# Attention probabilities turned by VectorE block transposes and a round trip through DRAM instead of TensorE transposes

### What is the reference?

```python
# x: 32 sequences x 128 tokens x 512; cond: 32 x 1024; 16 heads of 32; all float32
xn = layer_norm(x, norm_w, norm_b)
q  = (xn @ q_w + q_b).reshape(32, 128, 16, 32)
k  = (xn @ k_w + k_b).reshape(32, 128, 16, 32)
v  = ((xn @ v_w + v_b) * mask[:, :, None]).reshape(32, 128, 16, 32)
att = einsum('bnhl,bmhl->bnmh', q, k) + (1 - mask) * -1e6     # softmax over m
y  = einsum('bnmh,bmhl->bnhl', softmax(att, axis=2), v).reshape(32, 128, 512)
scale, shift = split(silu(cond) @ emb_w + emb_b, 2)
h  = layer_norm(y, sb_norm_w, sb_norm_b) * (1 + scale) + shift
out = x + silu(h) @ out_w + out_b
```

### Which lines change?

- The exponentials of slots 0 to 30 are written back over the scores in their banks. VectorE block-transposes each bank into `p_blocks`; one store puts the 1 MB into DRAM and four loads bring it back to `p_turns`, turned. Weighing reads `p_turns` with a view of four pieces of 32 columns. `probs` and `probsT` as buffers of their own are gone; slot 31 keeps the TensorE transposes.
- The scores of slot s + 1 wait until the four banks of slot s have been block-transposed, not only until the exponentials are done.
- The modulation of moved tiles goes from VectorE to ScalarE.
- The orders in a slot are new on every engine: TensorE projects q and k together ahead of the weighing and splits the output projection 6 + 6 around the transposes of y; the loads of turned z, y and probabilities are issued at the start of the following slot.

```diff
@@ -106,8 +106,14 @@
         k_T = sb("k_T", [P, GT])
         neg_max = sb("neg_max", [P, 2, HPT * GB])
         exp_sum = sb("exp_sum", [P, 2, HPT * GB])
-        probs = [sb(f"probs{h}", [P, GT]) for h in range(HPT)]
-        probsT = [sb(f"probsT{h}", [P, GT]) for h in range(HPT)]
+        p_blocks = sb("p_blocks", [P, HPT * GT])
+        p_turns = sb("p_turns", [P, HPT * GT])
+        p_dram = nc.dram_tensor("p_dram", [P, HPT * GT], F32)
+        probs = [p_blocks[:, h * GT:(h + 1) * GT] for h in range(HPT)]
+        last_probsT = [v[0][:, h, :] for h in range(HPT)]
         yT = sb("yT", [P, GT])
         rsum = sb("rsum", [P, HPT * GB])
...
@@ -213,6 +220,20 @@
                 if n >= GB:
                     sp.wait_ge(stored[n % GB], 16 * (n // GB))
                 sp.dma_start(res[:, n % GB, :], x[n]).then_inc(res_in[n % GB], 16)
+            def put_probs(s):
+                sp.wait_ge(probs_blocked, HPT * (s + 1))
+                if s > 0:
+                    sp.wait_ge(p_moved, 64 * s)
+                sp.dma_start(p_dram[:, :], p_blocks[:, :]).then_inc(p_put, 16)
+            def move_probs(s):
+                if s > 0:
+                    sp.wait_ge(av_done, s)
+                sp.wait_ge(p_put, 16 * (s + 1))
+                for c in range(HPT):
+                    sp.dma_start(p_turns[HD * c:HD * (c + 1), :].rearrange("p (a e) -> p a e", a=GB),
+                                 p_dram[:, :].rearrange("(a i) (c e) -> c i a e", a=GB, c=HPT)[c]).then_inc(p_moved, 16)
             def store(n):
...
@@ -263,6 +284,12 @@
             load_x(2 * GB)
             for s in range(SEQS + 3):
+                if within(s - 1) and s - 1 < LAST:
+                    move_probs(s - 1)
+                if 0 <= s - 5 < SEQS - GB:
+                    move_z2(s - 5)
+                if ZD <= s + 6 < SEQS:
+                    move_z(s + 6)
                 if s == 2:
...
@@ -276,16 +303,14 @@
                     load_mask_parts(s // KT + 1)
                 if GB <= s - 3 < SEQS:
                     load_res(s - 3)
+                if s < LAST:
+                    put_probs(s)
                 if s - 6 >= 0:
                     store(s - 6)
                 if 0 <= s - 4 < SEQS - GB:
                     put_z2(s - 4)
                 if ZD <= s + 7 < SEQS:
                     put_z(s + 7)
-                if 0 <= s - 4 < SEQS - GB:
-                    move_z2(s - 4)
-                if ZD <= s + 7 < SEQS:
-                    move_z(s + 7)
             for n in range(SEQS - GB + 1, SEQS):
...
@@ -352,7 +377,7 @@
                 pe.wait_ge(q_kept, s + 1)
                 pe.wait_ge(k_kept, s + 1)
                 if s > 0:
-                    pe.wait_ge(exp_done, HPT * s)
+                    pe.wait_ge(probs_blocked, HPT * s)
                 for b in range(GB):
                     cols = slice(b * TOK, (b + 1) * TOK)
...
@@ -370,23 +395,28 @@
                               tile_position=(HD * h, 0), skip_group_check=True)
                 last.then_inc(score_done, 1)
-            def turn_probs(s, h):
-                pe.wait_ge(exp_done, HPT * s + h + 1)
+            def turn_last_probs(h, bank):
+                pe.wait_ge(exp_done, HPT * LAST + h + 1)
                 for b in range(GB):
                     cols = slice(b * P, (b + 1) * P)
-                    last = nc.tensor.transpose(bank_t[:, cols], probs[h][:, cols], ident[:, :])
+                    last = nc.tensor.transpose(bank[:, cols], probs[h][:, cols], ident[:, :])
                 last.then_inc(probs_turned, 1)
             def weigh(s):
                 g, t = s // KT, s % KT
                 if t == 0:
                     pe.wait_ge(v_masked, GB * (g + 1))
-                pe.wait_ge(probsT_done, HPT * (s + 1))
+                if s < LAST:
+                    pe.wait_ge(p_moved, 64 * (s + 1))
+                else:
+                    pe.wait_ge(probsT_done, HPT)
+                turned = p_turns[:, :].rearrange("p (a h b n) -> p h b a n", a=GB, h=HPT, b=GB)
                 for b in range(GB):
                     cols = slice(b * P, (b + 1) * P)
                     for h in range(HPT):
-                        last = mm(bank_y[HD * h:HD * (h + 1), cols], v[g % 2][:, b, t * P + HD * h:t * P + HD * (h + 1)],
-                                  probsT[h][:, cols], start=True, stop=True, tile_position=(0, HD * h))
+                        moving = turned[:, h, b, :, :] if s < LAST else last_probsT[h][:, cols].rearrange("p (a n) -> p a n", a=GB)
+                        last = mm(bank_y[HD * h:HD * (h + 1), cols].rearrange("p (a n) -> p a n", a=GB),
+                                  v[g % 2][:, b, t * P + HD * h:t * P + HD * (h + 1)], moving, start=True, stop=True, tile_position=(0, HD * h))
                 last.then_inc(av_done, 1)
...
@@ -467,9 +497,9 @@
                     project_v(3, bank_b)
                     pe.wait_ge(cond_halved, 1)
                     turn_z(GB, bank_t)
-                if within(s - 1):
-                    pe.wait_ge(probsT_done, HPT * s - 1)
-                    turn_probs(s - 1, 3)
+                if s + 5 < ZD:
+                    pe.wait_ge(zT_done, s + 5)
+                    turn_z(s + 5, bank_t)
                 if within(s + 1):
                     if s == 0:
@@ -481,53 +511,38 @@
                     if (s + 1) % KT == 0:
                         pe.wait_ge(zT_done, s + 5)
                     project("q", s + 1)
+                    pe.wait_ge(v_added, min(s + 4, SEQS))
+                    project("k", s + 1)
+                if s == LAST:
+                    pe.wait_ge(out_added, s - 6)
+                    project_out(s - 6, bank_a)
+                    turn_last_probs(0, bank_t)
+                    pe.wait_ge(k_kept, SEQS)
+                    turn_last_probs(1, bank_b)
+                    turn_last_probs(2, score[0])
                 if within(s - 1):
                     if s >= 2:
                         pe.wait_ge(y_done, s - 1)
                     weigh(s - 1)
-                if s + 5 < ZD:
-                    pe.wait_ge(probsT_done, HPT * s) if s > 0 else pe.wait_ge(zT_done, GB + 1)
-                    turn_z(s + 5, bank_t)
-                if within(s + 1):
-                    pe.wait_ge(v_added, min(s + 4, SEQS))
-                    project("k", s + 1, 0, 4)
-                if within(s - 1):
-                    turn_y(s - 1)
-                if within(s + 1):
-                    project("k", s + 1, 4, 4)
-                if within(s):
-                    if s + 5 < ZD:
-                        pe.wait_ge(zT_done, s + 6)
-                    else:
-                        pe.wait_ge(probsT_done, HPT * s)
-                    turn_probs(s, 0)
-                if within(s + 1):
-                    project("k", s + 1, 8, 4)
-                if within(s - 6):
+                if s == LAST:
+                    turn_last_probs(3, score[1])
+                if within(s - 6) and s != LAST:
                     if within(s + 1):
                         pe.wait_ge(q_kept, s + 2)
-                    elif s == SEQS - 1:
-                        pe.wait_ge(out_added, s - 6)
                     else:
                         pe.wait_ge(out_added, s - 6)
-                    project_out(s - 6, bank_a, 0, 4)
+                    project_out(s - 6, bank_a, 0, 6)
                 if s in (1, 3):
                     pe.wait_ge(q_kept, s + 2)
                     if s == 1:
                         pe.wait_ge(cond_done, 1)
                     embed_parts(s // 2)
-                if within(s):
-                    pe.wait_ge(probsT_done, HPT * s + 1)
-                    turn_probs(s, 1)
-                if within(s - 6):
-                    project_out(s - 6, bank_a, 4, 4)
-                if within(s - 6):
-                    project_out(s - 6, bank_a, 8, 4)
+                if within(s - 1):
+                    turn_y(s - 1)
+                if within(s - 6) and s != LAST:
+                    project_out(s - 6, bank_a, 6, 6)
                 if s in (1, 3):
                     embed_sum(s // 2)
-                if within(s):
-                    pe.wait_ge(probsT_done, HPT * s + 2)
-                    turn_probs(s, 2)
                 if within(s + 4):
...
@@ -573,20 +588,30 @@
             def exponentials(s, h):
                 sc.wait_ge(max_done, HPT * s + h + 1)
+                if s == LAST and h == 0:
+                    sc.wait_ge(p_put, 16 * LAST)
+                into = score[h] if s < LAST else probs[h]
                 for b in range(GB):
                     c = h * GB + b
                     cols = slice(b * P, (b + 1) * P)
-                    last = act_fn(probs[h][:, cols], score[h][:, cols], ACT.Exp, bias=neg_max[:, s % 2, c:c + 1],
+                    last = act_fn(into[:, cols], score[h][:, cols], ACT.Exp, bias=neg_max[:, s % 2, c:c + 1],
                                   accum_out=exp_sum[:, s % 2, c:c + 1])
```

(99 more changed lines are left out.)

### Where does the old version spend its time?

The page is one execution under the profiler, slowest core; times in us unless marked ns, Lnnn a source line. Parts: engine busy times, 40 slices in busy tenths (PEclk is TensorE's granted clock), DMA queues, the critical chain, the costliest instruction groups (busy, mean ns, idle before and its releaser), DMA issues.

```text
span 575.6 us, 12359 instructions
## 1 busy us (share of the span) xinstructions
PE 545.6 (95%) x4515; PEld 425.9 (74%) x4515; DVE 408.3 (71%) x969; ACT 342.7 (60%) x1301; POOL 156.5 (27%) x149
## 2 busy tenths in 40 slices
PE   1999999989999999999999999999999999999677
PEld 1677776777778778777778777777777877787555
DVE  5755666668788777777778777777778665777593
ACT  1715676556666677665556567666556666677531
POOL 3131001123332223333333223323333111312245
PEclk9899999999999999999999999999999999999879
DMA  8641143012333333443333333343332212122313
GB/s 250 241 147 38 36 150 93 19 58 74 108 120 111 111 108 110 129 132 129 100 107 117 120 108 98 127 132 129 110 97 95 86 58 72 42 93 89 111 38 109
DMA packets 53603, 60.46 MB, mean 105 GB/s; under 512 B 5976, under 2 KB 30616, under 8 KB 53544
## 3 DMA queue, kind: packets, MB, share of 16 engines
q1 hardware_dynamic: 53272, 59.57, 31.6%
q0 software_dynamic: 160, 0.07, 0.0%
q10 hardware_dynamic: 112, 0.03, 0.0%
HBM read 38.63 MB, written 21.02 MB: 104 GB/s over the span
## 4 chain that ended last, share of the span: by engine, by line
PE 91%; DVE 4%; ACT 2%; DMA 1%; POOL 1%; issue 1%; ACTq 0%; DVEq 0%
PE bank_b L302 31%; PE bank_a L302 30%; PE bank_t L377 10%; PE score L360 6%; PE bank_y L388 6%; PE bank_y L395 3%; PE score L369 1%; DMA yT<-in_mask_BxS_ff_dram 1%; PE bank_t L339 1%; DVE probsT L815 1%; PE bank_a L449 1%; PE bank_t L302 1%; POOL zT_lo L717 1%; POOL res L713 1%; DVE y L843 1%
## 5 line engine op out<-in xcount | busy, mean ns | idle before, releaser
L579 ACT ACTIVATE probs<-score,neg_max 128x128 f32<-128x128 f32 x512 | 180.3, 381 | 0.0
L579 ACT ACTIVATION_READ_ACCUMULATOR probs<-score,neg_max 128x1 f32 x512 | 113.2, 221 | 0.0
L681 POOL TENSOR_TENSOR rstd<-var,minus_half 128x1 f32<-128x1 f32 (+1 forms) x37 | 27.6, 745 | 236.0 <-DVE var L775 184.7
L377 PE MATMUL bank_t<-ident,probs 128*128 128x128 f32 x512 | 79.2, 277 | 5.0 <-DVE probsT L815 4.3
L810 DVE TENSOR_REDUCE neg_max<-score 128x4 f32<-128x512 f32 x128 | 79.3, 680 | 2.8 <-PE score L369 2.6
L377 PEld LDWEIGHTS bank_t<-ident,probs 128*128 128x128 f32 x512 | 60.2, 140 | 28.2 <-issue 9.3
L686 POOL TENSOR_TENSOR v<-v,mask_tab 128x512 f32<-128x512 f32 x32 | 42.1, 1316 | 129.8 <-DVE v L804 129.8
L585 ACT ACTIVATE probsT<-bank_t 128x512 f32<-128x512 f32 x64 | 38.0, 594 | 63.5 <-PE bank_t L377 63.5
L597 ACT ACTIVATE hT_hi<-late 128x512 fp32r<-128x512 f32 x30 | 19.0, 633 | 88.0 <-DVE late L867 88.0
L815 DVE COPY probsT<-bank_t 128x512 f32<-128x512 f32 x64 | 44.2, 691 | 24.5 <-PE bank_t L377 24.5
L302 PE MATMUL bank_a<-zT_hi,wq_hi 128*128 128x512 f32 x128 | 54.1, 422 | 0.0
(11 more groups left out here) (163 smaller groups left out, 1079.5 us busy)
## 6 DMA issues: line engine op xcount, KB each, us to landing
late<-z_dram SPq DMA_DIRECT2D x152, 64.0 KB, 1.9
z<-in_x_dram SPq DMA_DIRECT2D x32, 256.0 KB, 2.8
res<-in_x_dram SPq DMA_DIRECT2D x32, 256.0 KB, 3.0
out_dram<-res SPq DMA_DIRECT2D x32, 256.0 KB, 2.0
z_dram<-late SPq DMA_DIRECT2D x28, 256.0 KB, 2.0
z_dram<-z_blocks SPq DMA_DIRECT2D x20, 256.0 KB, 2.0
late<-in_L_cond_emb_w_dram SPq DMA_DIRECT2D x2, 2048.0 KB, 8.0
z_turns<-z_dram SPq DMA_DIRECT2D x40, 64.0 KB, 1.9
```

Source lines behind the costliest of these rows:

```text
L377: last = nc.tensor.transpose(bank_t[:, cols], probs[h][:, cols], ident[:, :])
L579: last = act_fn(probs[h][:, cols], score[h][:, cols], ACT.Exp, bias=neg_max[:, s % 2, c:c + 1], accum_out=exp_sum[:, s % 2, c:c + 1])
L681: nc.gpsimd.tensor_tensor(rstd[:, cols], var[:, cols], minus_half[:, cols], ALU.pow).then_inc(rstd_done, count)
```

### What were the times without the change?

| What | Value |
|---|---|
| time, median of 3 | 576.66 us (575.52 to 577.23) |
| profiled execution | 577.51 us, its span 575.6 us, granted TensorE clock 0.988 |
| TensorE busy | 545.6 us, 95% |
| VectorE busy | 408.3 us, 71% |
| ScalarE busy | 342.7 us, 60% |
| GpSimd busy | 156.5 us, 27% |
| DMA | 60.46 MB, mean 105 GB/s; the hardware queue 31.6% of 16 engines |
| one 128x128 exponential on ScalarE | 381 ns and 221 ns for its sum, overlapped; one starts every 0.35 us |
| maxima of one bank on VectorE | 680 ns |
| copy of a turned bank | 691 ns on VectorE, 594 ns on ScalarE |
| block transpose 128x512 on VectorE | 0.71 us |
| modulation on VectorE | four pieces in 1.11 us |
| copy of q or of k on ScalarE | 0.69 us |

### Did it help?

The kernel now needs 8.1% more time.

The changed kernel takes 623.81 us (median of 4, 619.95 to 630.16) against 576.09 us before in the same comparison; the ratio is 1.0806, 95% interval 1.0749 to 1.0863. This ratio is of the three fast runs, without the one of 630.16 us that was slow. The page of the profiled execution (623.52 us), to be read against the earlier trace rows: engines, the chain that ended last, the costliest wait of TensorE, and the DMA issues with KB and us to landing.

The account below looks back on a forecast made before the run. TensorE, busy 100 of 100 us, was taken to bound the 16.05 us slot. At 14.8 us a slot, 28 x 1.25 = 35 us would be gained, nothing in the last slots, giving 541 us, range 526 to 562.

Parts of the forecast that it names:

- The transposes cost 1.7 us of TensorE a slot, and TensorE bounds the kernel: Steady slots: TensorE's work sets 16.05 us; four transpose groups of about 0.43 us go, leaving TensorE alone 14.3 us.
- VectorE and ScalarE form a row of about 14.5 us, so 14.8 us a slot: Each slot: maxima, exponentials, q copy, last block transpose and some 5 us of y, output and z work take 14.5 us.
- Moving 1 MB out and 1 MB back takes 4.5 to 5 us each, and what stands ahead of the weighing hides it: Probabilities' round trip: 4.5 to 5 us each way, hidden by the slot's rest and 5.6 us of q and k projections.
- The way to lose: Move back, issued after the z stores, lands about 3 us late: slot over 16.6 us, about 590 us; slower 0.10.
- DMA at 0.8 of its engines will make some slots wait: DMA per slot: 1.9 to nearly 4 MB, share 0.37 to about 0.8, so some slots wait for the probabilities.
- a line through two other transfers: Probabilities' moves: 256 KB in 2.0 us and 2048 KB in 8.0 us gave 4.5 to 5 us per 1 MB.

### Why was the prediction wrong?

The main cause: the probabilities reach TensorE too late, because their loads sit in a loop with the weighing that they feed. In the changed kernel SyncE issues the four loads behind the z store, which waits for the end of VectorE's slot, which waits for the weighing before; the loads then take 7.4 to 8.6 us in most slots from first issue to use. That loop is 15.8 us where it was shortest in the steady part, and the slot 17.5 us on average (weighings at 128.47 and 513.53 us of the trace, 22 slots apart), against 16.05 us a slot before. With all transfers kept and only the wait taken away, the weighing reading a constant tile instead, the kernel took 560.12 us; with the wait it takes 623.81.

- **The transposes cost 1.7 us of TensorE a slot, and TensorE bounds the kernel: held for before, and the saving was near.** TensorE was busy 100 of 100 us. Over 22 slots at full clock it was busy 351.95 us before and 317.73 us without transposes and wait: 16.0 and 14.4 us a slot, 1.6 us saved. But a saving pays only until the next row binds.
- **VectorE and ScalarE form a row of about 14.5 us, so 14.8 us a slot: right in most slots, too low on average.** Without the wait three slots of four took 14.76 us. Every fourth took 16.40, because the moments of y and a power on GpSimd come in; that I had left out, and it is worth 1.64 us x 8, about 13 us. The mean is (3 x 14.76 + 16.40) / 4 = 15.17. So even without any wait the kernel took 560 us, not the 541 that I predicted: 28 x (16.05 - 15.17) = 25 us would be gained, and 16 were. The traces put most of the rest at the two ends. From the fifth weighing to the last, 27 slots, the kernel without the wait gained (542.69 - 124.89) - (521.19 - 127.04) = 23.7 us; it reached the fifth weighing 2.1 us later, and from the last one to the end it took 4.6 us longer. What is slower there stays open.
- **Moving 1 MB out and 1 MB back takes 4.5 to 5 us each, and what stands ahead of the weighing hides it: this step failed, in the size of the move back and in the claim that it is hidden.** The store took 5.2 us in the median (3.8 to 7.1). The move back took 7.4 to 8.6 us in most slots from the first issue to the weighing: the fourth load is issued 1.4 us behind the first, and in four slots in a row it landed 5.9 to 7.0 us after its issue. And I counted the round trip as two transfers and not as a loop: the data lay in DRAM for 1.4 us in one slot and 3.1 us in the next before their loads were issued, behind the z store and the y work on VectorE, which the weighing releases. The two errors needed each other. The shortest loop is 15.8 us with 7.4 us of move back in it; with 4.5 to 5 us it would be some 13 us, an estimate from these numbers, and below the row of 14.8 us. The run with a quarter of the probabilities' bytes moved, in the same order and with the same waits, bears this out: 559.97 us. Which of the shape of the loads, their order in the queue and the other traffic makes the move back so long is not shown.
- **The way to lose, given as loads queued behind the z stores, 3 us late each time, 590 us, with slower at a chance of 0.10: this is what came.** The move back was indeed some 3 us longer than forecast. The slot came to 17.5 us and not 16.6, since the loop also holds the moments of y in every fourth slot and matmuls at the lower clock.
- **DMA at 0.8 of its engines will make some slots wait: the share was near, and the wait stood in nearly all slots and not in some.** The share came to 0.77. It is not itself the loss: with 0.94 and no wait on the loads the kernel ran in 560.12 us, and with a quarter of the bytes in 559.97. Load on the DMA engines slowed no compute engine here. It matters only through the time of the transfer that someone waits for.
- **The clock of TensorE was no term at all.** After a wait of 4.18 us TensorE was granted 0.55 on average over the next 6.3 us; the weighing then took 1.94 instead of 1.08 us and six output matmuls 2.86 instead of 1.57. The Trainium skill, "TensorE: Matmul & The Clock Gate", section "Part 1: The HAM clock gate", describes two levels, 1.2 and 2.4 GHz, and a fall to the lower one when the array has idled; the trace agrees, with 0.55 granted behind 4.18 us of idle time. Eight unused matmuls, 1.9 us, ahead of the wait in 22 slots brought the time from 623.81 to 607.81 us and the clock from 0.93 to 0.97. Over the whole profiled run TensorE was busy 521.0 us with the wait and 502.1 without it, for the same number of instructions: some 19 us of the 64 are slow matmuls, and some 44 us are idle time.

Two orders of the queue bear the loop out from both sides. With the loads of probabilities put ahead of the z store, and the z loads behind the store of the probabilities, the kernel took 591.79 us. With the loads put directly behind their own store it took 655.58 us: a 256 KB store of y behind 1 MB of loads landed after 6.5 us instead of 2.0, and another loop, 19 to 20 us in most slots, formed between SyncE's issues and the transfers that they wait for. The Trainium skill, "DMA: Bandwidth & Descriptors", section "Queues, rings and completion order", says that each DMA engine consumes the descriptors of a ring in order; the 6.5 us agree with that, but no run separates waiting in a ring from sharing the DMA engines.

What stays open: whether a second buffer and weighing one slot later still, which would take the transfer out of the loop, reaches the 560 us. It was not tried. If it did, that would be 2.6% against before, with this row on VectorE and ScalarE.

### What carries over to other kernels?

Before moving work from the bound engine to a DMA round trip, write down what each transfer's issue waits for, all that stands ahead of it in the same in-order queue, and follow it until it meets itself: if the use of the data is among it, the slot cannot be shorter than the sum of that loop, however idle the engines are. Measure the transfer in the form and company in which it will run, from the first issue to the use: a line through two other transfers gave 4.5 to 5 us here, and the four loads took 7.4 to 8.6. Add the slots that carry extra work, every fourth here, to the row. And where TensorE waits inside such a loop, look at the granted clock behind the wait: here waits of 2 to 4 us were often followed by the lower level, and the next stages of the same loop ran at half speed.

### What did the runs show of the hardware that I had not expected?

- A 256 KB store queued on SyncE behind 1 MB of loads took 6.48 us to land, where it took 2.0 in the kernel before. The 64 KB loads of turned z and y show the same: 1.9 us in the median before, 5.2 us in the changed kernel, where 1 MB of loads is issued ahead of them.
- DMA engines at 0.94 of their time, 256 GB/s, cost TensorE, VectorE and ScalarE nothing measurable: 560.12 us with 1 MB each way and no wait for it, 559.97 us with 256 KB; an exponential took 381 and 383 ns, a block transpose 711 ns in both.
- Extra matmuls that nobody reads, ahead of a wait, made the kernel 16 us faster; the granted clock from 100 to 560 us rose from 0.94 to 0.99.
